# A product moved from VectorE to GpSimd, and two router matmuls moved within their gap

**Trace summary.** One profiled execution on the slowest core, in us unless ns is written; L12 is line 12 of the kernel. 1 busy time (PEld: TensorE's weight loads), 2 busy tenths in 40 slices (PEclk: granted clock), 3 DMA queues, 4 the chain that ended last, 5 costly groups with the idle time before them and its releaser, 6 DMA issues.

```text
span 1163.3 us, 56694 instructions
## 1 busy us (share of the span) xinstructions
PE 1151.1 (99%) x23581; PEld 1104.0 (95%) x23581; DVE 893.1 (77%) x5908; ACT 509.4 (44%) x2417; POOL 86.8 (7%) x163
## 2 busy tenths in 40 slices
PE   9899999999999999999999999999999999999998
PEld 8699999999999999999999999999999999999975
DVE  5568887777878777887777788777778777778765
ACT  1444444444444444444444444444444444444433
POOL 1200000000000000000000000000000000000000
PEclk9999999999999999999999999999999999999999
DMA  9511001111101110100111110011111001011000
GB/s 345 220 26 31 17 17 31 31 31 31 31 4 31 31 31 30 31 25 10 30 31 30 31 31 12 22 31 31 30 31 26 9 30 31 30 31 26 3 7 11
DMA packets 43297, 44.20 MB, mean 38 GB/s; under 512 B 7432, under 2 KB 39696, under 8 KB 41760
## 3 DMA queue, kind: packets, MB, share of 16 engines
q1 hardware_dynamic: 40720, 39.70, 11.3%
q10 hardware_dynamic: 2256, 0.82, 0.3%
q0 software_dynamic: 64, 0.07, 0.0%
HBM read 35.89 MB, written 4.69 MB: 35 GB/s over the span
## 4 chain that ended last, share of the span: by engine, by line
PE 96%; DVE 2%; DMA 1%; issue 1%; ACT 0%; SPq 0%; ACTq 0%; POOL 0%; DVEq 0%
PE bank L422 48%; PE gate_rh L422 28%; PE gate_z L422 12%; PE gate_rh L425 7%; DMA xt<-in_xT 1%; DVE state L1293 0%; ACT hin L885 0%; DVE peak L1367 0%; DVE upeaks L1364 0%; DVE upeaks L1375 0%; DVE upeaks L1373 0%; DVE hist L1295 0%; DVE state L1297 0%; DVE upeaks L1356 0%; DVE ge L1139 0%
## 5 line engine op out<-in xcount | busy, mean ns | idle before, releaser
L422 PE MATMUL gate_rh<-state,whp 128*128 128x8 f16 x5122 | 247.0, 166 | 0.0
L885 ACT ACTIVATE rg<-gate_rh 128x16 f32<-128x16 f32 x512 | 93.7, 183 | 337.7 <-PE gate_rh L422 337.7
L422 PEld LDWEIGHTS gate_rh<-state,whp 128*128 128x128 f16 x5122 | 199.3, 96 | 24.9 <-issue 8.0
L422 PE MATMUL bank<-x,upw 128*128 128x128 f16 x2880 | 218.3, 218 | 0.0
L422 PE MATMUL gate_rh<-rhp,whp 128*128 128x8 f16 x5120 | 216.6, 166 | 0.0
L539 PEld LDWEIGHTS <-whp 128*128 128x128 f16 x2046 | 201.6, 99 | 4.5
L422 PEld LDWEIGHTS gate_rh<-rhp,whp 128*128 128x128 f16 x5120 | 181.2, 96 | 7.4 <-issue 0.5
L885 ACT ACTIVATE zg<-zsum 128x16 f32<-128x16 f32 x512 | 110.6, 216 | 166.6 <-DVE zsum L1282 166.6
L422 PE MATMUL gate_z<-state,whp 128*128 128x16 f16 x4096 | 179.7, 176 | 0.0
L425 PE MATMUL gate_rh<-state,whp 128*128 128x8 f16 x1022 | 170.9, 167 | 1.8 <-DVE state L1293 0.6
L425 PE MATMUL gate_rh<-rhp,whp 128*128 128x8 f16 x1024 | 171.4, 167 | 0.3 <-DVE rhp L1277 0.3
(11 more groups left out here) (202 smaller groups left out, 1929.8 us busy)
## 6 DMA issues: line engine op xcount, KB each, us to landing
gates<-gates_t SPq DMA_DIRECT2D x30, 512.0 KB, 5.3
aw<-in_aw SPq DMA_DIRECT2D x4, 2048.0 KB, 23.3
out<-osb SPq DMA_DIRECT2D x32, 128.0 KB, 2.7
xt<-in_xT SPq DMA_DIRECT2D x30, 128.0 KB, 4.4
rw<-in_rw SPq DMA_DIRECT2D x2, 1024.0 KB, 10.2
sw<-in_sw SPq DMA_DIRECT2D x3, 512.0 KB, 6.7
wh<-in_wh SPq DMA_DIRECT2D x3, 256.0 KB, 11.8
wx<-in_wx SPq DMA_DIRECT2D x3, 256.0 KB, 20.0
```

The source lines that it names most:

```text
L422: return pe.matmul(o, w, x, start=start, stop=stop, skip_group_check=True)
L885: return act.activation(o, i, f, **kw)
```

**Timings so far.**

| what | before |
|---|---|
| median of 3 runs | 1163.85 us (1162.99 to 1165.19) |
| the profiled execution's own time | 1164.93 us |
| its span | 1163.3 us |
| TensorE busy (PE) | 1151.1 us (99%) |
| VectorE busy (DVE) | 893.1 us (77%) |
| ScalarE busy (ACT) | 509.4 us (44%) |
| GpSimd busy (POOL) | 86.8 us (7%), 163 instructions |
| chain of waits that ended last | PE 96%, DVE 2%, DMA 1%, issue 1% |

**Computes.**

```python
x = x + L0(x, cond)   # shared SwiGLU + top-2 of 8 gelu experts, router: sigmoid(x @ router_w.T + t_bias)
# L1: a Haar pyramid whose every coefficient is multiplied by one gate per sequence and channel
gate = sigmoid(silu(cond @ W1.T + b1) @ W2.T + b2)
x = x + (x + haar_inverse(gate * haar(x)))
x = x + L2(x, cond)   # low-rank adapters around down (256x256), gelu, up (256x256)
def step(H, xs):      # L3: a GRU over the time steps
    xz, xr, xh = xs
    Z = sigmoid(xz + H @ Whz.T + bhz)
    R = sigmoid(xr + H @ Whr.T + bhr)
    H_tilda = tanh(xh + R * H @ Whh.T + bhh)
    H_new = Z * H + (1.0 - Z) * H_tilda
    return H_new, H_new @ Whq.T + bhq
```

**Modification.** GpSimd's program gets the product `l1`, at the start of each block's turn; VectorE's stream loses it from `late`. The product ahead of the steps, for the first block, stays on VectorE. In the gap of filling step 5 the router's two matmuls (`scores`) come ahead of x products 46 to 49, and `scores_done` is now raised by the last of these.

```diff
@@ -407,7 +407,15 @@
             pool.wait_ge(qsum_done, 1)
             pool.tensor_scalar(qsum16[:], qsum[:], LEAST_PEAK, None, ALU.max).then_inc(qsum16_done, 1)
 
+            def l1(m):
+                pool.wait_ge(x1_done, count(m, 1))
+                g = gate2[:].unsqueeze(2).to_broadcast([P, KC, STEPS, B])
+                pool.tensor_tensor(x2[:].rearrange("p k (t b) -> p k t b", b=B),
+                                   x1[:].rearrange("p k (t b) -> p k t b", b=B), g, ALU.mult).then_inc(x2_done, 1)
+
             def body(m, par, has_y, has_l23, has_l0, has_router):
+                if has_l23:
+                    l1(later(m, 1))
                 if has_router:
                     exp_scores(later(m, 3))
                     fit_sum(later(m, 3))
@@ -433,7 +441,7 @@
                 pe.wait_ge(x_in[par], pair_count(m, 16))
                 for k in range(KC):
                     i = mm(score_ps[slot], xt[:, par, k], rw[:, k], k == 0, k == KC - 1)
-                i.then_inc(scores_done, 1)
+                return i
 
             def up_chunks(ps_, w, par, chunks, done, last):
 
@@ -671,7 +680,7 @@
                 if has_y and s == 0:
                     y_products(later(m, -1), q, 9, Y_RUN)
                 if has_l0:
-                    for at, lo, hi in ((0, 0, 11), (1, 20, 24), (2, 24, 28), (3, 28, 42), (4, 42, 46), (5, 46, 50),
+                    for at, lo, hi in ((0, 0, 11), (1, 20, 24), (2, 24, 28), (3, 28, 42), (4, 42, 46),
                                        (6, 50, 64), (9, 73, 77), (10, 86, 96)):
                         if s == at:
                             x_products(m2, par, lo, hi)
@@ -690,8 +699,12 @@
                         l0_out(1, "r", (1, 2, 3), done=l0_done)
                         if m[1] < 0:
                             sum_q()
-                if has_router and s == 5:
-                    scores(later(m, 3), 1 - par)
+                    if s == 5:
+                        if has_router:
+                            scores(later(m, 3), 1 - par)
+                        i = x_products(m2, par, 46, 50)
+                        if has_router:
+                            i.then_inc(scores_done, 1)
                 if has_l23:
                     if s == 1:
                         mid_base(m1, (0,))
@@ -786,7 +799,7 @@
             for k in range(KC):
                 i = mm(A1[:, 0:EXPERTS], cond_tok[:, k], rtw[:, k], k == 0, k == KC - 1)
             i.then_inc(setup_pe, 1)
-            scores(m0, 0)
+            scores(m0, 0).then_inc(scores_done, 1)
             warm(WARM_CN)
             pe.wait_ge(ident_in, 16)
             pe.wait_ge(ready_dve, 1)
@@ -798,7 +811,7 @@
             shared_up(m0, 0)
             warm(WARM_GATED)
             gated_up(m0, 0)
-            scores(m1, 1, 1)
+            scores(m1, 1, 1).then_inc(scores_done, 1)
             pe.wait_ge(l1_in, 16)
             for half in range(KC):
                 for k in range(KC):
@@ -1252,10 +1265,7 @@
 
             def late(m, par, s, has_y, has_l23, has_l0, has_router):
 
-                m1, m3 = later(m, 1), later(m, 3)
-                if has_l23:
-                    if s == 1:
-                        l1(m1)
+                m3 = later(m, 3)
                 if has_router:
                     for at, k in ((7, 0), (8, 1), (9, 2), (10, 3), (11, 5), (12, 6), (13, 7), (14, 10)):
                         if s == at:
```

**Outcome.** The kernel now needs 0.97% more time.

The changed kernel takes 1174.5 us (median of 4 runs, 1173.89 to 1176.17) against 1163.42 us (1162.26 to 1165.19, 4 runs): a ratio of 1.0097, 95% interval 1.0081 to 1.0113, so 11.1 us slower. The profiled execution took 1176.17 us; its span is 1174.5 us, by chance the same figure as the median.

The account below looks back on a forecast made before the run. The recurrence through TensorE, VectorE and ScalarE was taken to bound the kernel, each wait paid once per block. Sum: 1163.85 + 14 − 2.2, near 1175.5 us; range 1160.5 to 1180.

Parts of the forecast that it names:

- GpSimd's product would last some 0.7 us: GpSimd's price for the moved multiply: 256 columns take an estimated 0.52 us, 0.7 with some start, ending near 589.85.
- x2 would still be early enough: In the step that makes x2: product ends near 589.85, ahead of TensorE's load of `down` at 590.16.
- If the two engines exclude each other: At rhp on the recurrence's path: rhp and TensorE wait 0.45 us a block, 14 us in all; held likelier than not.
- Without the multiply on VectorE a block gains 0.07 us: Ahead of zin, VectorE's multiply and TensorE's wait for x2 go: about 0.07 us a block, 2.2 us in 31.
- The router's new order: Router's matmuls swap places with four x products: 0.52 us of loads and 0.23 in either order, about nothing.

**Why the change made the kernel slower, as forecast.**

The main cause is shown: GpSimd's product of x1 and its gate, which reads SBUF, runs for 0.72 us just when VectorE makes `rhp` from two SBUF tensors on the recurrence's path. `rhp` lasts 0.62 us instead of 0.17 in each of the 31 blocks, ends 0.03 to 0.04 us behind the product, and the step grows from 2.13 to 2.50 us: 0.37 × 31 = 11.5 us, measured 11.1 (ratio 1.0097, 1.0081 to 1.0113).

- *GpSimd's product would last some 0.7 us, and x2 would still be early enough.* It lasts 0.724, and the forecast came from one product of 1536 columns and an allowance for the start. It ends at 595.84, and TensorE loads `down` at 596.49. With a second, unused product on GpSimd beside VectorE's own the kernel took 1180.2 us against 1163.58: nobody waited for its output, so no late x2 is needed for the loss.
- *If the two engines exclude each other, `rhp` waits 0.45 us a block, 14 us.* This branch, held likelier than not, came true: the busy time of the `rhp` instructions grew by 13.4 us. A GpSimd product of half the width held `rhp` for 0.24 us, and the kernel took 1170.71 us against 1164.45; released 0.3 us earlier, so that it was nearly through when `rhp` began, it cost nothing that can be measured (1163.76 against 1164.45). A memset of 0.74 us in the same place, which writes and doesn't read, left `rhp` at 0.17 us and the kernel at 1165.04 against 1163.58. So neither the load on GpSimd nor its writes do it. Its reads are what is left, at that moment and for that long, though no run has the reads without the multiplication.
- *How the 0.45 us were arrived at was in part luck.* The forecast let the product start the moment x1 is written and end at 589.85, though 0.7 us from x1's end at 589.08 make 589.78, and it counted `rhp`'s wait only until 589.75. In the changed kernel the product starts 0.08 us behind x1's end and ends 0.58 us behind the start of `rhp` (595.26 to 595.84). Had `rhp` done all its own 0.17 us of work behind that end, the price would be 0.58 us a block, 18 us in all. It ended 0.04 us behind the product, and so the price was 0.45.
- *Without the multiply on VectorE a block gains 0.07 us, 2.2 us in all.* The trace bears it out: the x loads and the load of `down` stand 0.19 us apart instead of 0.26, and the step grew by 0.37 us where `rhp` alone grew by 0.44 to 0.45. With the product back on VectorE and only the router's order changed the distance is 0.26 again (585.53 to 585.79), and with the unused product on GpSimd the step grew by all that `rhp` did, 0.51 us. No run isolates this gain in total time.
- *The router's new order is worth about nothing.* With the product back on VectorE and only that order changed, the kernel took 1164.14 us against 1163.58 (ratio 1.0001, 0.999 to 1.0013).

The forecast of 14 and −2.2 us, near 1175.5, met 1174.5; the two terms came out at about 13.4 and −2.2. What the profile before could not settle was whether the engines exclude each other at all: it had one wide GpSimd product, during the setup, and no VectorE instruction with two SBUF inputs beside it. The one VectorE instruction beside it has one input in PSUM and kept its time (0.69 us). Hence the wide range.

The Trainium skill (SBUF — State Buffer, Who interferes with whom) says that a VectorE instruction with two SBUF inputs contends with a GpSimd instruction that reads SBUF, and not with one that only writes there. The runs here agree: 0.62 us beside the product, 0.17 beside the memset. The Trainium skill (SBUF — State Buffer, Summary: rules for kernel authors) also says that the second to issue is blocked until the first is finished. For the three products that held `rhp` that is so (it ended 0.03 to 0.04 us behind them); for the router's exponential on GpSimd, on record for 1.67 us, it is not (`rhp` kept its 0.18), and there the measurement decides.

**What to carry to other kernels.**

A product moved to GpSimd, which was busy 7% of the time, cost 11 us here because it met an instruction of the critical path. Before giving GpSimd an elementwise product, look at what VectorE does in the same 0.7 us and whether that has two SBUF inputs. The instruction that was held shows no more idle time than before; it shows a longer duration, so compare the maximum of a line's durations, not its mean. A short placement test with an unused instruction tells whether another slot would be free: here an unused product of half the width was free 0.3 us earlier, and cost 6.3 us when x1 released it. The earlier place lies ahead of x1's end (588.26 against 588.45), so it could not have held the real product.

**What the runs showed of the hardware.**

The time that a GpSimd instruction is on record for and the time that it holds `rhp` are not always the same. The router's exponential reads two SBUF tensors too, of 8 columns, and is on record for 1.67 us, yet `rhp`, which begins 0.20 us behind its start, keeps its time (timeline of the changed kernel):

```profile
606.16 1.67 POOL L382 TENSOR_TENSOR expn<-euler,score 128x8 f32<-128x8 f32 x1 [10.32 <-DVE score L1058]
...
606.36 0.18 DVE L1287 SCALAR_TENSOR_TENSOR rhp<-rg,hist 128x16 f16<-128x16 f32 x1 [0.28 <-ACT rg L898]
```

That is so in all 29 steps of the changed kernel in which the two meet: `rhp` takes 0.174 to 0.178 us. So this instruction does not hold `rhp` to its own end. That its few columns are read at the start and the rest is arithmetic would fit, but was not tried.
